# Graph network kernel, edge layer: two half sums trade places with the weight matmuls around them on TensorE, and VectorE takes over the sum of a dot product from GpSimd

### What is the reference?

```python
r = edge_vec / jnp.linalg.norm(edge_vec, axis=1, keepdims=True)
sh1 = SQRT3 * r
xs, xd = (x[edge_src], x[edge_dst])
s1 = jnp.concatenate([xs[:, :8], xd[:, :8]], axis=1)
v1 = jnp.concatenate([xs[:, 8:].reshape(E, 8, 3), xd[:, 8:].reshape(E, 8, 3)], axis=1)
w = _mlp(emb, fc1_w1, fc1_w2)
vdot1 = jnp.einsum('euk,ek->eu', v1, sh1) / SQRT3
s_t = a1 * (jnp.einsum('eu,euw->ew', s1, Wss) + jnp.einsum('eu,euw->ew', vdot1, Wvv))
v_t = a1 * (jnp.einsum('eu,euw->ew', s1, Wsv)[:, :, None] * sh1[:, None, :] + jnp.einsum('euk,euw->ewk', v1, Wvs))
# a second product of the same kind, with w2 from the second MLP, gives edge_out
...
return jax.ops.segment_sum(edge_out, edge_dst, num_segments=num_nodes)
```

### What does the change do?

On TensorE, each half of the second half sum of net 1 now comes one pair of weight matmuls earlier. On GpSimd, only the product with the direction is left; VectorE sums its three elements with one reduction, at the end of its step, before the last `join_b`.

```diff
--- before.py
+++ after.py
-        vr_two = sb("vr_two", [P, T, 16])
...
@@ GpSimd, along
                 if past(lo, 1):
 
                     pool.wait_ge(vdot_done, i)
-                if past(lo, 2):
-
-                    pool.wait_ge(w_used, a_end(i - 2, None if lo is None else lo - 2))
                 pool.nop(nofuse=True)
                 pool.tensor_tensor(vr[:], v1[:, b % 2], direction(i).unsqueeze(2).to_broadcast([P, T, 16, 3]), ALU.mult
                                    ).then_inc(vr_made, 1)
-                pool.wait_ge(vr_made, 2 * i + 1)
-                pool.nop(nofuse=True)
-                pool.tensor_tensor(vr_two[:], vr[:, :, :, 0], vr[:, :, :, 1], ALU.add).then_inc(vr_made, 1)
-                pool.wait_ge(vr_made, 2 * i + 2)
-                pool.nop(nofuse=True)
-                pool.tensor_tensor(s1[:, b % 2, :, :, 2], vr_two[:], vr[:, :, :, 2], ALU.add).then_inc(vdot_done, 1)
...
@@ TensorE, body
+                sum_b(1, range(0, 4))
                 weights(2, 3, net=1)
-                sum_b(1, range(0, 4))
+                sum_b(1, range(4, 8))
                 weights(4, 5, net=1)
-                sum_b(1, range(4, 8))
                 windows(0)
                 windows(1)
                 weights(6, 7, net=1)
...
@@ VectorE
+            def vdot_sum(b, i, lo):
+
+                dve.wait_ge(vr_made, i + 1)
+                if past(lo, 2):
+
+                    dve.wait_ge(w_used, a_end(i - 2, None if lo is None else lo - 2))
+                dve.tensor_reduce(s1[:, b % 2, :, :, 2], vr[:], AX_X, ALU.add
+                                  ).then_inc(vdot_done, 1)
...
@@ VectorE, body
+                if has(lo, -1):
+                    vdot_sum(b + 1, i + 1, None if lo is None else lo + 1)
                 if has(lo, 1):
                     join_b(i, lo, 1)
+            vdot_sum(0, 0, 0)
             run(dve, body)
```

### What did one profiled run look like?

The page is one execution under the profiler, slowest core; times in us unless marked ns, Lnnn a source line. Parts: engine busy times, 40 slices in busy tenths (PEclk is TensorE's granted clock), DMA queues, the critical chain, the costliest instruction groups (busy, mean ns, idle before and its releaser), DMA issues. The chain is left out here.

```text
span 6064.2 us, 131893 instructions
## 1 busy us (share of the span) xinstructions
PE 4195.2 (69%) x29794; PEld 3405.3 (56%) x29794; DVE 4658.2 (77%) x10510; ACT 2490.3 (41%) x7406; POOL 4231.5 (70%) x4582
## 2 busy tenths in 40 slices
PE   3243343444434332899999999999999999999997
PEld 2122222222222221777777777777777777777776
DVE  3355655566656556899999999999999999899995
ACT  1000000000000000566666666666666666666663
POOL 4777777777777731777777777777777777777771
PEclk9966666666666665999999999999999999999997
DMA  4222222222222214777777777777777777777772
GB/s 103 46 58 61 60 58 63 61 63 63 58 62 58 55 23 106 165 165 166 168 166 162 168 165 168 164 165 165 166 166 164 168 167 166 164 167 166 164 168 65
DMA packets 629210, 739.45 MB, mean 122 GB/s; under 512 B 383640, under 2 KB 526744, under 8 KB 626808
## 3 DMA queue, kind: packets, MB, share of 16 engines
q0 software_dynamic: 166400, 384.48, 34.4%
q1 hardware_dynamic: 462376, 351.18, 20.7%
HBM read 313.88 MB, written 94.20 MB: 67 GB/s over the span
## 5 line engine op out<-in xcount | busy, mean ns | idle before, releaser
L977 POOL DMA_INDIRECT source<-table,idx_b x1664 | 1727.4, 1038 | 708.4 <-issue 472.5
L458 POOL DMA_INDIRECT rows<-table,idx_c x1664 | 1609.3, 967 | 573.1 <-issue 506.8
L1095 PE MATMUL p_sumb<-prodb,ident 128*128 128x192 f32 x6656 | 1264.2, 334 | 1.0 <-DVE prodb L1289 1.0
L1095 PEld LDWEIGHTS p_sumb<-prodb,ident 128*128 128x128 f32 x6656 | 1163.5, 196 | 83.2 <-issue 6.4
L1080 PE MATMUL p_w<-prod,ident 128*128 128x192 f32 x6656 | 1189.7, 327 | 6.8 <-DMA prod<-prod 6.7
L528 PE MATMUL win<-hot,rows 128*35 128x128 f32 x3328 | 653.0, 376 | 752.5 <-DVE hot L764 732.8
L1058 PE MATMUL p_w<-w_part,hid 96*128 96x512 bf16 (+1 forms) x3328 | 928.4, 361 | 328.5 <-DVE prod L1310 268.2
L1080 PEld LDWEIGHTS p_w<-prod,ident 128*128 128x128 f32 x6656 | 1114.2, 190 | 72.0 <-DMA prod<-prod 11.0
L528 PEld LDWEIGHTS win<-hot,rows 128*35 128x35 f32 x3328 | 502.7, 159 | 973.8 <-issue 617.4
L776 DVE TENSOR_TENSOR acc<-acc,win 35x128 f32 x1664 | 465.3, 280 | 468.2 <-issue 257.5
L1304 DVE TENSOR_TENSOR prod<-p_w,v 128x768 f32<-128x768 f32 x832 | 789.9, 949 | 12.3 <-PE p_w L1080 12.1
(11 more groups left out here) (173 smaller groups left out, 4136.1 us busy)
## 6 DMA issues: line engine op xcount, KB each, us to landing
prod<-prod POOLq DMA_DIRECT2D x416, 768.0 KB, 6.1
dst_row<-local_d SPq DMA_DIRECT2D x208, 512.0 KB
hid<-hid_d SPq DMA_DIRECT2D x208, 384.0 KB
hid_d<-high SPq DMA_DIRECT2D x312, 128.0 KB
nodes<-parts_d SPq DMA_DIRECT2D x1664, 24.0 KB
rows<-table,idx_c POOLq DMA_INDIRECT x1664, 2.5
hid_d<-middle SPq DMA_DIRECT2D x208, 128.0 KB
source<-table,idx_b POOLq DMA_INDIRECT x1664
```

What stands on the lines that cost most here:

```text
L458: pool.indirect_dma_start(rows[:, s, t], None, table, bass.IndirectOffsetOnAxis(ap=idx_c[:, s, t:t + 1], axis=0)).then_inc(rows_landed[s][ ...
L977: pool.indirect_dma_start(source[:, b, t], None, table1, bass.IndirectOffsetOnAxis(ap=idx_b[:, b, t:t + 1], axis=0)).then_inc(source_lande ...
L1095: mm = pe.matmul(p_sumb[:, h * HT * OB:(h + 1) * HT * OB], ident[:], prodb[:, h, :, u, 0:OB], start=(u == 0), stop=(u == 7))
```

### How long did it take before?

| What | Value |
|---|---|
| Time, median of 3 runs | 6064.83 us (6060.33 to 6065.9) |
| The profiled execution: time, span | 6066.03 us, 6064.2 us |
| Busy share of the span: TensorE, VectorE, GpSimd, ScalarE | 69%, 77%, 70%, 41% |
| Mean granted clock of TensorE over the span | 0.846 |
| Waits of the stretch from 3000 to 5800 us: steps in it | 164 |

### Did it help?

The edit saved 2.7% of the run time.

The changed kernel takes 5902.35 us (median of four runs, 5898.7 to 5904.57), against 6064.44 us for the kernel before on the same chip: a ratio of 0.9733, interval 0.9716 to 0.975. The profiled execution took 5904.57 us, with a span of 5902.8 us. The forecast had the direction and half of the size.

What follows compares the result with a forecast made beforehand. The edge layer was taken as bound by VectorE and TensorE taking turns. Terms of -0.73 and +0.38 gave -0.35 us a step, about -73 us over 208 steps, plus another 10 us saved: 5982 us, range 5905 to 6060.

Steps and rivals of the forecast that it cites:

- What binds the kernel, and how the exchange acts: Edge layer: VectorE and TensorE take turns; the second quarter would end near 4020.9 us, before VectorE is ready at about 4021.6.
- The size of that term: VectorE's wait before tiles 4, 5 of net 1: three quarters of 0.975 us a step gone, 0.73 us.
- The price of the reduction: VectorE's added reduction: about 0.48 us a step, only filling ScalarE's copy wait in a quarter of steps, 0.38 us net.
- GpSimd off the path: GpSimd's three operations become one; they were off the path, its product ready some microseconds before the reduction; no time counted.
- The way to the other side: TensorE's chain sets the step: a third of 0.975 us saved, reduction costs 0.48 us; about 6097 us; slower 0.16.
- The further 10 us: TensorE, with its idle time filled, may be held up less: another 10 us off the whole time.

### Why the prediction had the direction right and only half of the size

**The main cause** is the exchange on TensorE: it takes away, whole, the stop that VectorE made in every step before tiles 4, 5 of net 1. That stop cost 1.06 us of a step of 17.09 us and is 0.00 us after. With the exchange alone, and the dot product left on GpSimd, the kernel took 5920.37 us, a ratio of 0.9754 to the kernel before, where the full change reached 0.9733. Both quarters of the second half sum (matmuls 0 to 3 and 4 to 7) must move for it. With VectorE summing the dot product, the ratio was 1.0014 with neither moved, 1.0002 with only the first and 1.0016 with only the second.

**What binds the kernel, and how the exchange acts: right.** The prediction said that the first quarter would fill TensorE's idle time, and that the second would end before VectorE is ready for tiles 4, 5, by about 0.7 us. In the step read from the changed kernel it ended 0.93 us before.

**The size of that term: this step failed.** Of the 0.975 us a step that the profile prints as idle before tiles 4, 5, the prediction took three quarters as gone, 0.73 us, because in steps with a lower clock some of the wait should stay. None stayed, and 1.06 us went, for two reasons. First, the steps with the lower clock ended as well. Before, 31 of 192 steps met it, all of them behind the turn of the program's loop, which holds four steps; after, none did. I had taken the lower clock as given. By the steps of that place with and without it, it cost 0.19 us a step on the mean of all steps, which is within the 1.06. Why it went stays open: with the reduction on VectorE and TensorE's order of before, the stop stayed, at 0.83 us, and yet only 3 of 30 stretches of the lower clock were left. Second, an idle time on the page is less than what the stop costs: VectorE starts an operation about 0.09 us before the one ahead has ended (a product of 0.55 us starts 0.46 us ahead of the next), and that overlap is lost where it waits, so that 0.975 us of idling were 1.06 us of the chain.

**The price of the reduction: right alone, too high net.** The reduction on VectorE was put at 0.48 us and took 0.45 us from its start to the next start. That it would partly fill the wait for ScalarE's copy was right too, but the prediction credited 0.10 us, and that wait fell by 0.17 us from before to changed (with the reduction left out it is 0.21 us longer than in the changed kernel), while the join and the messages, which VectorE makes behind tiles 4, 5, became 0.05 us shorter. Without any sum, neither on GpSimd nor on VectorE, the kernel took 5856.45 us (ratio 0.9654), so in the changed kernel the reduction costs 0.8 points net, about half of what its 0.45 us would be.

**GpSimd off the path: right for waits, wrong for time.** VectorE did not wait for GpSimd's product, which was ready 3.3 us before the reduction (4016.87 and 4020.15 us in one step). But the prediction counted GpSimd's adds as free, and they are not: with the exchange alone VectorE's two message operations took 606 and 523 ns in place of 396 and 358 ns, and in the trace they stand beside the adds and GpSimd's product behind them. When the changed kernel made these adds again for nobody, the same operations took 630 and 498 ns and the kernel 5948.47 us (ratio 0.9806). So, beside the exchange, moving the sum was nearly free: it put 0.45 us into VectorE's chain and took 0.44 us of slowing and 0.10 us of waiting for the copy out of it. With TensorE's sequence of before, the same move gave 6077.72 us (ratio 1.0014).

**The way to the other side** was that the wait only moves to the weights of tiles 4, 5. It did not come about: VectorE does not wait for the weights of tiles 4, 5 in the stretch read. That wait appears where the second quarter alone is moved (0.43 us in the three of four steps that do not lie behind the loop's turn).

The sum as forecast was -0.73 for the wait and +0.38 for the reduction net, -0.35 us a step; measured, it was -1.06 for the wait and +0.23 for all else, -0.83 us. Of the 0.48 us that were missing, 0.33 lie in the wait and 0.15 in the rest. The further 10 us for TensorE being held up less have no row: what lies outside these terms took 14.19 us a step both before and after.

### What carries over to other kernels?

Where two engines take turns, look for work that stands behind a wait it does not need, and move all of it: either half of the moved work, moved alone, left the time as it was (ratios 1.0002 and 1.0016). Take a regular stop at its full cost, with the lost overlap: 1.06 us here, where the idle time read 0.975 us. A granted clock that stays up is not by itself a gain: with only the first quarter moved it was near full speed and the time did not fall. And before work is called free because it is on another engine, look at what runs beside it: two GpSimd adds that VectorE did not wait for raised the ratio by 0.73 points, and the reduction in VectorE's own sequence by 0.79.

### What was not expected of the hardware?

VectorE's operations with two inputs in SBUF slow down beside a GpSimd operation that reads SBUF, and the other way round: the first message operation from 352 ns with only the reduction moved to VectorE (TensorE's order of before) to 606 ns with only TensorE's order changed and 630 ns in the changed kernel with GpSimd's two adds made as well, GpSimd's first add from 410 ns in the kernel before to 591 ns with only TensorE's order changed. In the changed kernel the first message operation still takes 396 ns on average: in about one step of five GpSimd's product with the edge weights stands beside it, and there it takes 555 ns. Products that read one input from PSUM do not slow down. In the changed kernel with the two adds made as well:

```profile
4000.98 0.55 DVE L1372 TENSOR_TENSOR prodb<-p_w,vt 128x384 f32<-128x384 f32 x1
4001.13 0.41 POOL L1034 TENSOR_TENSOR vr_two<-vr 128x128 f32<-128x128 f32 x1
...
4001.69 0.81 POOL L1037 TENSOR_TENSOR unread<-vr_two,vr 128x128 f32<-128x128 f32 x1
4002.04 0.67 DVE L1383 TENSOR_TENSOR msg<-cv,vec_s 128x192 f32<-128x192 f32 x1
```

The product keeps its 0.55 us with an add beside it, and the message takes 0.67 us. The Trainium skill, page "SBUF — State Buffer", section "Who interferes with whom", states this: a VectorE instruction with two SBUF inputs contends with a GpSimd instruction that reads SBUF, and one with at most one SBUF input does not, outside the modes that use two ports. The traces agree: with only TensorE's order changed, the first message operation takes 606 ns and the product 547 ns. The same section says that on trn2 a reduction never contends; no run here puts GpSimd's adds beside one.

At the turn of the loop ScalarE came late to its next operation, with up to 3.0 us of idle time in the kernel before and 3.8 us in the changed one that the profile puts down to no semaphore; VectorE's wait for it is 1.64 us on average in that step before the change and 0.95 us after. The Trainium skill, page "Runtime: NRT & Kernel Launch", section "Instruction fetch mechanics", says that a taken branch whose target lies outside the present window has to wait for a fetch; no run here shows what ScalarE did in that time.

When the clock falls stays open. With only the reduction moved to VectorE, TensorE was idle for longer than before (1.59 us a step against 1.51 us, from 3000 to 5000 us), and yet there were 3 stretches of the lower clock in place of 30. In the 192 steps read, it was met only in the place behind the loop's turn, in every kernel that met it.
